# Plain attention: the turn of the maxima and ScalarE's copies two steps earlier

**Profile.** How to read it: one execution, slowest core, us unless ns; L and a number is a source line. 1 busy time by engine, 2 the same in 40 slices (tenths; PEclk the granted TensorE clock), 3 DMA queues, 4 the chain that set the end, 5 groups by cost and what they waited for, 6 DMA issues and landing times. The chain is left out here.

```text
span 1928.0 us, 40032 instructions
## 1 busy us (share of the span) xinstructions
PE 1691.6 (88%) x13793; PEld 1036.5 (54%) x13794; DVE 1259.7 (65%) x2258; ACT 1079.0 (56%) x2084; POOL 579.1 (30%) x487
## 2 busy tenths in 40 slices
PE   7979888999899799999775599999999659999997
PEld 4642222222376344444464488888888535556555
DVE  6768878899376577778387255555555357666763
ACT  5527777888645277777552244444444235555552
POOL 5634699860052033333357200000000233222000
PEclk9988989999999699999886799999999869999999
DMA  6742666540134222110434212222221332222000
GB/s 222 242 146 71 208 207 207 187 129 21 47 105 123 67 58 81 50 48 27 199 124 164 85 55 61 57 60 55 63 60 55 118 132 70 86 77 65 33 12 22
DMA packets 111012, 188.08 MB, mean 98 GB/s; under 512 B 17041, under 2 KB 83617, under 8 KB 107041
## 3 DMA queue, kind: packets, MB, share of 16 engines
q1 hardware_dynamic: 104160, 168.52, 27.1%
q0 software_dynamic: 6144, 16.79, 2.6%
q10 hardware_dynamic: 576, 1.05, 0.1%
HBM read 112.12 MB, written 69.74 MB: 94 GB/s over the span
## 5 line engine op out<-in xcount | busy, mean ns | idle before, releaser
L1173 DVE TENSOR_REDUCE a_nm<-a_psS 128x2 f32<-128x1024 f32 (+1 forms) x384 | 434.4, 1175 | 57.4 <-PE a_psS L1023 46.1
L1153 ACT ACTIVATE a_prob<-a_psE 128x512 f32<-128x512 f32 (+2 forms) x660 | 337.1, 562 | 102.1 <-PE a_psE L1045 98.4
L1045 PE MATMUL a_psE<-wall 50*128 50x512 f16 (+3 forms) x1024 | 284.3, 352 | 28.3 <-DMA wall<-a_nrow 16.7
L1023 PE MATMUL a_psS<-wall 49*128 49x512 f16 (+4 forms) x1024 | 268.8, 364 | 30.1 <-DVE a_nm L1173 13.4
L1760 ACT ACTIVATE rows<-ex_psH,ex_b 128x256 f32<-128x256 f32 x312 | 130.8, 470 | 214.9 <-PE ex_psH L1791 214.9
L1791 PE MATMUL ex_psH<-ex_xT,wall 128*128 128x256 f16 x1872 | 232.1, 274 | 6.1 <-DVE ex_xT L1696 3.4
L1805 PE MATMUL ex_psY<-wall,ex_hl 128*128 x1872 | 229.8, 273 | 0.9 <-DVEq L1707 0.4
L1045 PEld LDWEIGHTS a_psE<-wall 50*128 50x128 f16 x1024 | 75.0, 95 | 265.2 <-ACT a_prob L1153 110.8
L2003 POOL DMA_INDIRECT la_yg<-s_ys,slots x64 | 64.0, 1000 | 474.2 <-POOLq L2512 455.7
L1791 PEld LDWEIGHTS ex_psH<-ex_xT,wall 128*128 x1872 | 182.6, 98 | 32.8 <-issue 11.1
L1805 PEld LDWEIGHTS ex_psY<-wall,ex_hl 128*128 128x128 f16 x1872 | 179.9, 98 | 31.4 <-issue 11.0
(11 more groups left out here) (279 smaller groups left out, 2926.3 us busy)
## 6 DMA issues: line engine op xcount, KB each, us to landing
s_qk<-wall SPq DMA_DIRECT2D x32, 512.0 KB, 3.2
wall<-s_qk SPq DMA_DIRECT2D x128, 128.0 KB
xall<-in_w SPq DMA_DIRECT2D x16, 1024.0 KB, 12.0
s_ew<-xall SPq DMA_DIRECT2D x16, 1024.0 KB, 9.1
wall<-s_ew SPq DMA_DIRECT2D x14, 1024.0 KB, 10.7
rows<-s_xs SPq DMA_DIRECT2D x39, 256.0 KB, 2.6
s_ys<-ex_yo SPq DMA_DIRECT2D x39, 256.0 KB, 2.2
t_xin<-in_x SPq DMA_DIRECT2D x16, 512.0 KB, 4.1
```

The lines of the kernel that those rows point to most:

```text
L1023: last = pe.matmul(psS[:, bank, col:col + n], Q6[s][at:at + SROWS, pr, t * P:(t + 1) * P], K6[s][at:at + SROWS, pr, 0:n], start=True, stop ...
L1045: last = pe.matmul(psE[unit % NE][:, col:col + w], K6[s][at:at + EROWS, pr, t * P:(t + 1) * P], Q6[s][at:at + EROWS, pr, S - w:S], start=T ...
L1153: act.activation(prob_of(unit)[:, 0:w], psE[unit % NE][:, 0:w], ACT.Exp, scale=ESC).then_inc(p_ready, 1)
L1173: dve.tensor_reduce(nm[G % NM_BUF][:, t, :, i], psS[:, at:at + 2, 0:n], axis=AX.X, op=ALU.max, negate=True).then_inc(s_free, 1)
```

**Timings so far.**

- time, median of 3: 1932.01 us (1931.44 to 1937.31)
- profiled execution: 1929.81 us, span 1928.0 us
- 150 to 470 us, VectorE maxima (L1173): 221 of 1221 ns, 262.4 us
- same, ScalarE exponentials (L1153): 441 of 603 ns, 242.9 us
- 420 to 450 us, busy of 30 us: PE 28.86, DVE 28.15, ACT 26.49, DMA share 0.19
- 300 to 330 us, busy of 30 us: PE 24.71, DVE 23.67, ACT 22.28, DMA share 0.60

**Computes.**

```python
kh = (k @ Wk.T + bk).reshape(B, Sk, H, HD).transpose(0, 2, 1, 3)
...
scores = jnp.einsum('bhqd,bhkd->bhqk', qh, kh)
scores = jnp.where(mask[:, None, :, :], scores, jnp.asarray(-jnp.inf, scores.dtype))
attn = jax.nn.softmax(scores, axis=-1)
ctx = jnp.einsum('bhqk,bhkd->bqhd', attn, vh)
...
x = x + _L0_xattn_ref(ctx_1024, ctx_1024, _layernorm(x, axis=-1), mask_Bx1xS2_bf1, ...)
```

**Patch.** For the plain attention alone, the turn stands after the third pair of maxima instead of the fourth, in step 6 instead of 8 (behind the weighing of that step). ScalarE's part_high stands before exponential 2 instead of 3, its evacuate behind exponential 2 instead of 3, its shift_rows before exponential 7 instead of 9. The order in which pairs and turn take the banks follows EARLY, and so does VectorE's normalise.

```diff
-    EARLY = 4
+    EARLY = 4 if causal else 3
...
                         if G + g >= 0:
                             weigh(G + g, t)
-                    if j == 8:
+                    if j == 2 * EARLY:
                         turn(G)
...
-                    if k == (2 if causal else 3) and G + 1 < G_ALL:
+                    if k == 2 and G + 1 < G_ALL:
                         part_high(G + 1)
-                    if k == (8 if causal else 9) and G + 1 < G_ALL:
+                    if k == (8 if causal else 7) and G + 1 < G_ALL:
                         shift_rows(G + 1)
...
-                    if k == (5 if causal else 3) and G > 0:
+                    if k == (5 if causal else 2) and G > 0:
                         evacuate(G - 1)
```

**Estimate beforehand.** VectorE was taken to pace the plain attention's quiet groups: +8 us over about 17 of them, about -4 us where TensorE waits for shift rows, sum +4 to +5 us, so 1936.5 us, range 1921 to 1949.

**Outcome.** The kernel needs nearly the same time, 0.4% less.

| | before | after |
|---|---|---|
| median (15 runs each) | 1932.86 us (1924.64 to 1939.96) | 1926.64 us (1921.65 to 1931.65) |
| ratio | | 0.996, 95% interval 0.9947 to 0.9974 |
| profiled execution | 1929.81 us, span 1928.0 us | 1929.95 us, span 1928.1 us |
| first load of the next phase, issued at | 521.06 us | 512.83 us |
| 420 to 450 us, busy of 30 us, PE / DVE / ACT | 28.86 / 28.15 / 26.49 | 29.32 / 28.78 / 26.68 |

The change makes the kernel faster by 0.4%. The two profiled executions have the same span all the same: the plain attention ends 8.2 us earlier after the change, but from there to the end the profiled execution of before took 1928.0 - 521.06 = 1406.9 us and the one after 1928.1 - 512.83 = 1415.3 us, in phases that the change leaves alone.

A forecast was written before the change was run, and what follows sets the result against it.

The forecast's parts named there:

- wait 0.9 us behind weighing and turn: Plain attention, quiet groups: VectorE's third pair ends at 426.19, both turns near 427.1, so VectorE waits about 0.9 us before normalising.
- The weighing was thought to start 0.2 us later than before: TensorE in a quiet group: weighing was expected from about 424.9, where it starts at 424.70 before the change.
- 1.06 + 0.39 + 0.66 = 2.11 us: TensorE's weighing, turning the maxima and turning the output follow each other without new scores, taken as 2.1 us.
- 0.45 of today's 0.5 us of gaps: VectorE in quiet groups: some of today's roughly 0.5 us of gaps go, set against the new 0.9 us wait.
- 0.45 us more per quiet group: Net lengthening claimed for each quiet group of the plain attention, paced by VectorE: 0.45 us.
- a term that the prediction put at nothing: VectorE's own work in a quiet group: the prediction said the change sums no work away.
- the prediction's 17 quiet groups: About 17 quiet groups of the plain attention, over which the net lengthening was to add 8 us.
- some 10 us of TensorE's 19.1 us of waits: Weight preparation, 13 waits: shift rows issued about 0.6 us earlier give back some 10 us of TensorE's waiting.
- about 4 us net: Weight preparation: the waits given back, less 13 x 0.45 us, make about -4 us.
- The way to the other side that the prediction named: Earlier rows end nearly all 19.1 us of waits, VectorE's gap stays under 0.3 us: about 1922 us; faster by over 0.3%, 0.25.

**Why the prediction was wrong.**

The main cause of the gain: the turn after the third pair of maxima, with its copy before exponential 7, shortens a quiet group (one without weight preparation beside it) on VectorE from 10.82 to 10.58 us, and brings SyncE's issues of the shift rows and of the loads behind them forward in the 13 groups in which the weights are prepared. With these two moves alone the kernel took 1925.21 us against 1936.56 (ratio 0.9936); with ScalarE's two other moves alone, its rounding of the maxima and its copy of the output, 1936.76 (ratio 1.001).

- *The prediction let VectorE wait 0.9 us behind weighing and turn in each quiet group. This step failed: it waited 0.45 us.* Two terms were mis-sized. The weighing was thought to start 0.2 us later than before; counted from the sixth pair's maxima it starts after 5.69 us, where it started after 5.65. And the recorded durations were laid end to end, 1.06 + 0.39 + 0.66 = 2.11 us. From the weighing's start at 427.50 to VectorE's start at 429.39 it is 1.89 us, since the turn starts 0.88 us into the weighing's 1.06. The Trainium skill says under "TensorE: Matmul & The Clock Gate", Step-by-step: what each phase is for, that the drain of one matmul overlaps the filling of the next; the trace agrees in so far as starts here stand closer than durations.
- *Against this wait it set 0.45 of today's 0.5 us of gaps, and so came to 0.45 us more per quiet group.* All 0.5 us went, and with the wait at 0.45 us that alone makes about -0.05 us. The rest of the measured -0.24 us is a term that the prediction put at nothing: the eight maxima take 9.49 us in one run, where they took 7.14 + 1.23 + 1.23 = 9.60 us, and they and the normalise stand about 0.1 us closer together. In the kernel before, both waits were for scores that TensorE formed only behind a weighing (at 425.71 and 429.20). With the normalise one pair earlier, VectorE has two pairs of maxima ahead of it at the second of these places instead of one, and the scores behind the weighing come in time. Over the prediction's 17 quiet groups this is -4 us instead of +8. This sign decided the outcome.
- *It let the earlier rows give back some 10 us of TensorE's 19.1 us of waits, about 4 us net.* The direction of that stretch was right and the size near, but by luck: the waits stayed, 20.2 us. In the preparation a group starts when a weight load has landed, and the rows are served behind it (TensorE started 0.34 or 0.35 us behind GpSimd in a group of each of three kernels). The Trainium skill says under "DMA: Bandwidth & Descriptors", Queues, rings and completion order, that each DMA engine consumes descriptors in ring order; the trace agrees in so far as the rows, issued behind the weight load on SyncE's queue, were of use only 0.34 us after that load. The path that sets the pace is then: start of a group, copy of the maxima, row issue, loads issued behind it, some 12 us of landing, start of a later group. The change shortens its first part: at the full clock, from TensorE's start to the row issue, it is 237.69 - 231.31 = 6.38 us before and 247.71 - 242.04 = 5.67 us after. With the rows early but the loads behind them held until exponential 11 the kernel took 1945.04 us against 1934.31, slower than without the change; with rows and loads held by about 1.4 us it took 1939.04 against 1936.56, and quiet groups still lasted 10.58 us. With the change the path is at its end: SyncE then waits 16.2 us in 12 of the 13 groups for GpSimd before the store ahead of the weight load (3.8 us in 5 groups before), so there rows that were issued earlier still would not have brought the load forward.
- *It had no term for TensorE's clock, and on that the size of this stretch hangs.* In the profile of before the clock fell to 1.2 GHz for a few microseconds in six of the 13 groups, each time when TensorE had waited 1.95 to 2.41 us for its rows. Such a group lasted 13.50 to 15.10 us; the seven at the full clock 10.82 to 12.22. With the change the waits add up to as much but are more even, and the clock fell in one of 13 groups. Over all eight kernels profiled, the stretch took 152.3 to 156.5 us with no such group or one. It took 161.8 to 166.8 us with five or six: in the kernel before, and in the two kernels whose loads were held longest (about 1.4 us, and until exponential 11). The last two suggest that loads which land later bring such groups. That the change itself makes them rarer is not shown: with the turn in its old place and ScalarE's two moves there was one only, and each kernel has one profile. At the full clock its other 12 groups took 11.87 us on average, and those of the change 11.84: there the shorter way to the row issue alone brings next to nothing.
- *The sum.* The 13 groups took 161.8 and 156.5 us in the two kernels with the turn in its old place, and 155.4, 152.7, 152.3 and 154.4 us in the four with the new place whose loads were held little or not at all: on average 159.2 - 153.7 = 5.5 us (4 predicted), with six falls of the clock in one of the first two. Of the 8.2 us by which the plain attention ended earlier in the profile after, 6.5 us lie in these 13 groups and 3.1 us in the groups on both sides of them; 1.3 us were lost behind the last maxima (23.93 us to the end instead of 22.61), mostly in the last two groups, for which VectorE takes no maxima beside them. These shares come from single profiles; holding rows and loads by about 0.95 us gave a ratio of 0.998 (0.9959 to 1.0), which fits a partial loss and doesn't measure it.
- *The way to the other side that the prediction named* had two conditions, that the waits for the rows nearly end and that VectorE's new gap stays under 0.3 us. Neither held (20.2 us; 0.45 us). It gave "faster by over 0.3%" a chance of 0.25. The range of 1921 to 1949 us held the time, the forecast of 1936.5 us did not get the direction.

**What to carry to other kernels.**

When a block of matmuls is moved, lay it out by the starts of its instructions in a trace and look at how much work the consumer still has ready at each place, not only at how long the block is: here a longer block at a place where the consumer waits once (0.45 us) cost less than two shorter ones that it waited for in turn (0.19 and 0.31 us). Here a wait for a small DMA behind a large one on the same queue was a wait for the large one; issuing the large one later, with the small one as early as ever, cost all that had been gained. Where a wait paces a loop through its own issue list, the waits can add up to as much while the loop gets shorter. Before the gain of a stretch is shared out between causes, compare the granted clock of its groups: here it parts the long stretches from the short ones.

**What the runs showed of the hardware that was not expected.**

- A row of 2 KB, issued 6.6 us before TensorE could go on (247.71 to 254.27), was of use 0.34 us after a load of 1 MB that had been issued 5.8 us ahead of it.
- A wait of about 2 us could cost more than itself. In the kernel before TensorE waited 2.17 us for its rows, and from 255.6 to 258.8 us its granted clock was 0.50, the lower of its two levels; the weighing took 1.94 us instead of 1.06, though TensorE was at work again. From 258.8 to 262.0 us the clock was 0.99:

```profile
254.98 0.09 PEld L1045 LDWEIGHTS a_psE<-wall 50*128 50x128 f16 x1 [2.17 <-DMA wall<-a_nrow]
...
255.95 1.94 PE L1061 MATMUL a_psO<-a_prob,wall 128*32 128x512 f32 x8
...
259.58 1.06 PE L1061 MATMUL a_psO<-wall 128*32 128x512 f32 x8
```

- With the turn alone the preparation ran into a new floor: between 253.87 and 356.93 us GpSimd waited for no load and began one of an expert's two weight matrices every 11.45 us, above the 10.53 us of the quiet groups. There more speed in the attention's engines would bring nothing:

```profile
276.77 5.37 POOL L939 TENSOR_SCALAR xall<-xall 128x2048 f32<-128x2048 f32 x1
...
288.24 5.36 POOL L939 TENSOR_SCALAR xall<-xall 128x2048 f32<-128x2048 f32 x1
...
356.93 5.37 POOL L939 TENSOR_SCALAR xall<-xall 128x2048 f32<-128x2048 f32 x1
```
